# First transpose group of a head pair copied from PSUM by ScalarE instead of VectorE

**Trace summary.** One profiled execution on the slowest core, in us unless ns is written; L12 is line 12 of the kernel. 1 busy time (PEld: TensorE's weight loads), 2 busy tenths in 40 slices (PEclk: granted clock), 3 DMA queues, 4 the chain that ended last, 5 costly groups with the idle time before them and its releaser, 6 DMA issues. The chain is left out here.

```text
span 2155.1 us, 44946 instructions
## 1 busy us (share of the span) xinstructions
PE 1915.3 (89%) x13345; PEld 1484.6 (69%) x13345; DVE 1834.7 (85%) x5311; ACT 1384.2 (64%) x3669; POOL 131.9 (6%) x124
## 2 busy tenths in 40 slices
PE   5989589999999999969988696899999999999689
PEld 4878467777777777747877574677777777777467
DVE  6867679999999999977775796999999999999777
ACT  3546167767777777745562684777677777677477
POOL 0012100000000000000020240000000000000042
PEclk9999689999999999989999797999999999999789
DMA  2002000000000000000020321000000000000033
GB/s 65 1 11 69 26 16 7 11 5 5 10 3 8 10 3 8 1 26 1 1 59 1 94 83 36 9 4 10 8 3 10 5 5 10 5 5 1 1 110 86
DMA packets 69838, 44.89 MB, mean 21 GB/s; under 512 B 9760, under 2 KB 62528, under 8 KB 69696
## 3 DMA queue, kind: packets, MB, share of 16 engines
q1 hardware_dynamic: 69696, 43.39, 7.2%
HBM read 32.80 MB, written 2.10 MB: 16 GB/s over the span
## 5 line engine op out<-in xcount | busy, mean ns | idle before, releaser
L513 ACT ACTIVATE a_prob<-a_prob,a_neg_max 128x512 f32<-128x512 f32 (+3 forms) x1024 | 568.6, 559 | 224.9 <-DVE a_neg_max L572 224.9
L572 DVE CUSTOM_DVE_ANT_0 a_prob<-bank,a_rel 128x512 f32<-128x512 f32 (+3 forms) x1024 | 440.0, 486 | 13.4 <-issue 9.8
L447 PE MATMUL bank<-ident,a_prob 128*128 128x128 f32 x2560 | 377.4, 279 | 51.0 <-DVE a_pt L579 40.4
L447 PEld LDWEIGHTS bank<-ident,a_prob 128*128 128x128 f32 x2560 | 292.1, 141 | 156.8 <-DVE a_pt L579 94.3
L601 DVE TENSOR_SCALAR a_prob<-a_prob,a_inv 128x512 f32<-128x512 f32 (+3 forms) x1024 | 314.9, 383 | 4.5
L464 PE MATMUL bank<-a_pt,a_v 128*64 128x512 f32 (+3 forms) x2048 | 303.9, 439 | 0.0
L579 DVE COPY a_pt<-bank 128x512 f32<-128x512 f32 x384 | 262.7, 685 | 3.5 <-PE bank L447 3.4
L464 PEld LDWEIGHTS bank<-a_pt,a_v 128*64 128x64 f32 x2048 | 135.6, 136 | 152.9 <-issue 119.2
L513 ACT ACTIVATION_READ_ACCUMULATOR a_prob<-a_prob,a_neg_max 128x1 f32 x1024 | 196.3, 192 | 0.0
L412 PE MATMUL bank<-a_k_pair,a_q_pair 64*128 64x128 f32 (+3 forms) x1024 | 180.9, 348 | 8.3 <-DVE a_k_pair L588 4.9
L534 ACT COPY a_av_t<-bank 128x512 f32<-128x512 f32 x128 | 75.2, 588 | 161.9 <-PE bank L464 161.9
(11 more groups left out here) (240 smaller groups left out, 3731.7 us busy)
## 6 DMA issues: line engine op xcount, KB each, us to landing
t_w<-in_L_ffn_w SPq DMA_DIRECT2D x64, 256.0 KB, 3.8
early<-in_L_ffn_w SPq DMA_DIRECT2D x32, 256.0 KB, 3.1
a_xt_seq<-a_xt_hi SPq DMA_DIRECT2D x64, 64.0 KB, 1.8
a_xt_seq<-a_xt_lo SPq DMA_DIRECT2D x64, 64.0 KB, 1.9
x_tokens<-in_L_attn_x SPq DMA_DIRECT2D x4, 512.0 KB, 6.7
out<-x_tokens SPq DMA_DIRECT2D x8, 256.0 KB, 2.4
early<-in_L_attn_w_qkv SPq DMA_DIRECT2D x2, 512.0 KB, 4.9
a_wo<-in_L_attn_w_out SPq DMA_DIRECT2D x2, 512.0 KB, 5.7
```

The source lines that it names most:

```text
L447: ins = pe.transpose(turn_to[c][:, col:col + P], prob[:, ring, u, src:src + P], ident[:])
L513: nc.scalar.activation(tile, tile, ACT.Exp, bias=neg_max[:, ring, o:o + 1], scale=-1.0, accum_out=total[:, ring, o:o + 1]).then_inc(s_e, 1)
L572: nc.vector.tensor_tensor_reduce(out=prob[:, ring, u, at:at + size], in0=score_at(u, i), in1=rel[:, T - size:T], scale=-slope, scalar=-MAS ...
```

**Old kernel.**

- time, median of 3 runs: 2157.97 us (2156.65 to 2158.49)
- the profiled execution: time, span: 2156.97 us, 2155.1 us
- granted TensorE clock, mean of the span: 0.958 of full speed
- PE busy: 1915.3 us (89%)
- DVE busy: 1834.7 us (85%)
- ACT busy: 1384.2 us (64%)
- 400 to 600 us, in the first attention layer: PE, DVE, ACT busy: 192.04, 187.36, 142.61 of 200 us

**Task.**

```python
x = x + 0.5 * ffn0(layernorm(x))
x = x + attn0(layernorm(x))
x = x + 0.5 * ffn0(layernorm(x))
x = x + 0.5 * ffn1(layernorm(x))
x = x + attn1(layernorm(x))
x = x + 0.5 * ffn1(layernorm(x))

# one attention layer, 16 heads of 64, 8 sequences of 512 tokens
sim  = einsum('bhid,bhjd->bhij', q * SCALE, k)   # + slopes * distance in the first layer
attn = softmax(where(causal, sim, -inf), axis=-1)
out  = einsum('bhij,bhjd->bhid', attn, v)
y    = out.reshape(b, n, 16 * 64) @ w_out        # + b_out in the first layer
```

**Change tried.** ScalarE copies transposed group 0 right after the first exponential of its slot; VectorE no longer copies it and runs its eight shifts without a copy between them. The counts in the waits follow: the copies by ScalarE are now three for each pair and those by VectorE two. The two copy functions themselves are unchanged.

```diff
--- before.py
+++ after.py
@@ -401,7 +401,7 @@
                         for u in range(2):
 
                             if i == 0 and u == 0 and past(n - 1):
-                                pe.wait_ge(s_ta, 2 * n - 2)
+                                pe.wait_ge(s_ta, 3 * n - 3)
                             if i == 0 and u == 1 and past(n - 3):
                                 pe.wait_ge(s_x, n - 3)
                             if i == 1 and u == 0 and past(n - 2):
@@ -428,18 +428,18 @@
                         pe.wait_ge(s_n, n + 1)
 
                     if c == 0 and past(n):
-                        pe.wait_ge(s_td, 3 * n - 1)
+                        pe.wait_ge(s_td, 2 * n - 1)
                     if c == 1 and past(n):
-                        pe.wait_ge(s_td, 3 * n)
+                        pe.wait_ge(s_td, 2 * n)
                     if c == 2:
-                        pe.wait_ge(s_td, 3 * n + 1)
+                        pe.wait_ge(s_ta, 3 * n + 1)
                     if c == 3:
                         if not isinstance(n, int) or n + 1 < N_PAIRS:
                             pe.wait_ge(s_sh, 8 * (n + 1) + 4)
                         else:
-                            pe.wait_ge(s_ta, 2 * n)
+                            pe.wait_ge(s_ta, 3 * n)
                     if c == 4:
-                        pe.wait_ge(s_ta, 2 * n + 1)
+                        pe.wait_ge(s_ta, 3 * n + 2)
                     for u, j in TURNS[c]:
                         for i in range(j, TT):
                             col = PT_AT[u, j] - 512 * c + P * (i - j)
@@ -449,8 +449,8 @@
 
                 def sum_values(b, k):
                     n, p, ring = PAIRS * b + k, k % PAIRS, k % 2
-                    pe.wait_ge(s_td, 3 * n + 3)
-                    pe.wait_ge(s_ta, 2 * n + 2)
+                    pe.wait_ge(s_td, 2 * n + 2)
+                    pe.wait_ge(s_ta, 3 * n + 3)
                     pe.wait_ge(s_vc, 8 * b + k // 4 * 4 + 4)
                     if not isinstance(n, int) or n + 2 < N_PAIRS:
 
@@ -537,8 +537,12 @@
                     if "O" in work:
                         av_copy(b, k - 3)
                     if "S" in work:
-                        for o in range(3):
-                            exponential(b, k, o)
+                        exponential(b, k, 0)
+                    if "T" in work:
+                        turn_copy(b, k - 1, 0)
+                    if "S" in work:
+                        exponential(b, k, 1)
+                        exponential(b, k, 2)
                     if "T" in work:
                         turn_copy(b, k - 1, 1)
                     if "S" in work:
@@ -617,12 +621,7 @@
 
                 def slot(b, k, work):
                     if "S" in work:
-                        for o in range(4):
-                            shift(b, k, o)
-                    if "T" in work:
-                        turn_copy(b, k - 1, 0)
-                    if "S" in work:
-                        for o in range(4, 8):
+                        for o in range(8):
                             shift(b, k, o)
                     if "T" in work:
                         turn_copy(b, k - 1, 2)
```

**After the run.** Slower: a run takes 2.5% more time than it did.

The changed kernel takes 2210.64 us, median of 4 runs (2209.39 to 2212.66), against 2157.98 us (4 runs, 2156.65 to 2158.49) before: 52.7 us slower, ratio 1.0249, 95% interval 1.0236 to 1.0262. The span of the profiled execution is 2210.9 us. It lies inside the forecast range; the forecast of 2215 us was 4.4 us too high.

What follows compares the result with a forecast made beforehand. The prediction took the loop from shift 0 through ScalarE's exponentials to k_high, k_low and back as the bound: 124 x 0.46 = 57 us, 2158 + 57 = 2215 us, with 2196 to 2228 us eight times in ten.

Steps and rivals of the forecast that it cites:

- VectorE's saved copy is worth nothing: VectorE ahead of k_low: taking away a copy of 0.60 us only widens the gap there, 65.8 us in all.
- ScalarE's stretch up to k_high counts, and not its load: ScalarE from shift 0 to k_high, running without a pause: the added copy makes k_high and k_low 0.46 us later.
- the copy itself would not wait: ScalarE after its first exponential: group 0 is transposed by then, so the copy shouldn't wait; no time added.
- TensorE gains only slack: TensorE ahead of transposes: its 40.4 us of waits for VectorE's copies mostly go, giving it only slack.
- the loop through ScalarE alone set the slot before: Attention slots: shift 0, ScalarE's exponentials, k_high, k_low and back set the period; 0.46 us more in each of 124 slots.
- a term about 9 us too large: The added ScalarE copy over all slots with scores, transposes and a projection: 124 x 0.46 = 57 us.
- all three engines nearly full: Attention slots: all three engines nearly full, so the wait that ends last counts; no time of its own.
- The way to the other side: ScalarE ahead of k_high: unseen slack absorbs the copy, VectorE's saving counts; about 2118 us; faster by over 0.2% given 0.05.

**Why the prediction was right, and where one step of it was too large.**

**The main cause.** The kernel handles one head pair in each slot of a pipeline. VectorE's first pass over a pair's scores is called shift 0; k_high is ScalarE's high part of the next pair's k, and k_low is VectorE's low part, which waits for it. ScalarE's copy of the first transposed group (group 0) lies in the loop that sets the slot: shift 0 (VectorE), exponentials and copies (ScalarE), k_high (ScalarE), k_low (VectorE), the rest of VectorE's slot, shift 0. It made the way from shift 0 to k_low 0.46 us longer (5.69 to 6.15 us) and a regular slot 0.39 us longer (10.17 to 10.56 us). Adding a copy of that size to ScalarE at that place, with VectorE left as it was, took the kernel from 2156.8 to 2212.6 us, 55.8 us more, where the whole change costs 52.7 us. TensorE's clock has no part in it: in the stretches of 300 to 900 us and 1400 to 1900 us, inside the two attention layers, the granted clock was 0.99 to 1.00 of full speed in the traces of both kernels and of all four variants.

**That VectorE's saved copy is worth nothing: right.** The prediction said that 0.60 us less ahead of k_low only widens VectorE's gap. The trace shows 98.3 us of waiting ahead of k_low where there were 65.8, and 103.6 us ahead of q_low (the low part of q, just before it) where there were 14.6, all of it ended by ScalarE. The page of the Trainium skill "Perfetto Trace Analysis", section "Optimizing Scalar/DVE Operations", says that with a saturated DVE it may make sense to move work to the scalar engine. Here VectorE was busy for 187.4 of 200 us and ScalarE for 142.6 of 200, and the move still cost 52.7 us; the measurement decides, and what decided it was which of the two ends the other's wait.

**That ScalarE's stretch up to k_high counts, and not its load: right.** With the sixth exponential moved behind k_high in the changed kernel, ScalarE had as much to do and the time fell to 2164.0 us, by 46.6 us. With group 0 on ScalarE but group 1 given to VectorE in exchange, 2150.1 us: group 0 on ScalarE is harmless where the stretch stays as short as before. That the copy itself would not wait was right too: all 384 of ScalarE's copies of transposed groups waited 4.7 us for TensorE together.

**That TensorE gains only slack: right.** Its waits of 40.4 us for VectorE's copies went, and 75.8 us for VectorE's scaling took their place.

**The step that missed: that the loop through ScalarE alone set the slot before, so that all of 0.46 us would show.** In regular slots a second loop was 0.07 to 0.09 us longer. From shift 0 it goes to VectorE's copy of group 0, on to TensorE's transposes of group 2, which use the same PSUM bank, and by TensorE to the next pair's scores and shift 0. In the slot from 704.14 to 714.31 us TensorE's only idle time was 0.24 us ahead of group 2, ended by that copy. Two runs show the second loop. With k_high one exponential earlier in the kernel before, regular slots stayed at 10.17 us and shift 0 waited 0.38 us for the scores. With the bank freed earlier, by ScalarE, and ScalarE's stretch unchanged, the slot fell to 10.09 us. The medians over all slots of both attention layers say the same. From k_low to the next shift 0 it is 4.41 us in the changed kernel and 4.41 us with the bank freed earlier, against 4.49 us before. With k_high earlier in the kernel before, shift 0 to k_low fell from 5.69 to 5.30 us, the rest rose from 4.49 to 4.88 us, and the slot kept its length. So a loop of about 10.09 us grew by 0.46 to 0.47 us, and only what exceeded 10.17 us counted: 0.39 us. The prediction took VectorE's row of 0.52 us of idle time as proof that its path had no other wait; the hold at shift 0, which the view doesn't list as idle time, was in the same timeline (2.45 us from the scaling to shift 0, and 2.38 us once nothing held it).

**The sum, and some luck in it.** Predicted 124 x 0.46 = 57 us; with 0.39 us it would have been 48 us. From shift 0 of the first pair to that of the last, the first attention layer took 651.75 us before and 677.39 us after, 25.6 us more, and the second 651.39 and 676.20 us, 24.8 us more. That is 50.4 us. It is over 48 because the slots at the start of a layer and the one in eight that also takes the layer norm statistics grew by other amounts; seven of these long slots in the first layer grew by 0.21 to 0.73 us, one of them from 12.06 to 12.57 us. The medians differ by 52.7 us, and the spans of the two profiled executions by 55.8 us, so that 5.4 us of the latter lie outside these stretches; what makes them stays open. The forecast came within 4.4 us in part because a term about 9 us too large met growth that it hadn't counted.

**A reading that was wrong:** the prediction began with all three engines nearly full in the attention slots. ScalarE was busy for 142.6 of 200 us, 71%. Nothing in the sum rested on it.

**The way to the other side**, slack ahead of k_high and a time of 2118 us, didn't come about: k_high starts 5.55 us behind shift 0 after the change and 5.09 us before.

**What to carry to other kernels.**

Before moving work from a fuller to an emptier engine, find the wait on the fuller one that the emptier one ends: if the work leaves from ahead of that wait on one side and lands ahead of it on the other, it costs its whole length, whatever the busy shares say. Then look for a second loop of nearly the same length, by comparing the gaps between starts that should be back to back; it sets how much of a loss shows, and how little a repair of the first loop brings (moving one exponential behind k_high brought 6.5 us in the kernel before, and 46.6 us in the changed kernel). Where a loop through an engine sets the time, the order within that engine can be the cheaper lever: what another engine waits for goes first.

**What the runs showed of the hardware.**

ScalarE's 128x512 copy between SBUF tiles, in the kernel that had one copy added and nothing taken away, took 0.60 us and 0.51 us from its start to that of the next exponential; a copy of the same size from PSUM took 0.57 us and 0.46 to 0.47 us. The two differ in their source, by 0.04 to 0.05 us, and the slot with the SBUF copy is 10.60 us where the changed kernel's is 10.56. VectorE was reading the copied SBUF tile in the same stretch, and no run here tells that apart. The page of the Trainium skill "Perfetto Trace Analysis", section "Optimizing Scalar/DVE Operations", gives the scalar engine an access overhead of about 93 ns on SBUF and 51 ns on PSUM; the difference, 42 ns, agrees with these rows in size.

The change also shows an exchange rate: a 128x512 copy out of PSUM cost VectorE 0.60 us from its start to that of the next instruction and ScalarE 0.46 us, so that the two engines together have less work after the change (DVE 74.7 us less, ACT 60.6 us more), in a kernel that is slower.
